# Scores of two blocks inside the first, and transpositions one pair later, in a fused attention loop

**Trace summary.** How to read it: one execution, slowest core, us unless ns; L and a number is a source line. 1 busy time by engine, 2 the same in 40 slices (tenths; PEclk the granted TensorE clock), 3 DMA queues, 4 the chain that set the end, 5 groups by cost and what they waited for, 6 DMA issues and landing times.

```text
span 4874.2 us, 55657 instructions
## 1 busy us (share of the span) xinstructions
PE 3561.9 (73%) x19664; PEld 2058.8 (42%) x19664; DVE 2350.7 (48%) x6160; ACT 1699.9 (35%) x3889; POOL 1015.6 (21%) x1193
## 2 busy tenths in 40 slices
PE   4666766766667676676667786878868777886877
PEld 2433434334334343343434443453534445453444
DVE  3454554534555445454454454535445463544444
ACT  1221322312324123142223435344443444344344
POOL 1021021210212102112123232313212231221221
PEclk8776777767767677687767788978879897987988
DMA  1100001001000010000001212121120212112021
GB/s 73 17 3 12 5 3 16 0 3 16 3 14 3 3 16 3 14 3 3 14 13 45 53 27 56 36 51 36 40 57 19 55 40 56 36 40 57 19 46 28
DMA packets 101266, 125.98 MB, mean 26 GB/s; under 512 B 23539, under 2 KB 88309, under 8 KB 100726
## 3 DMA queue, kind: packets, MB, share of 16 engines
q1 hardware_dynamic: 89462, 91.82, 9.3%
q0 software_dynamic: 11520, 30.44, 2.3%
HBM read 33.73 MB, written 4.19 MB: 8 GB/s over the span
## 4 chain that ended last, share of the span: by engine, by line
PE 57%; DVE 14%; ACT 10%; issue 6%; DMA 6%; POOL 3%; SPq 3%; POOLq 0%; DVEq 0%; ACTq 0%
PE banks L1719 6%; PE banks L1681 5%; PE banks L1670 4%; PE banks L1692 4%; PE banks L1707 3%; PE banks L1466 3%; PE banks L1654 2%; ACT e_raw_scores L798 2%; PE banks L1460 2%; PE banks L1655 2%; DMA b_key_parts<-arena 2%; PE banks L1519 2%; DMA e_mixed_odd<-e_raw_scores 2%; SPq L462 2%; PE banks L1507 2%
## 5 line engine op out<-in xcount | busy, mean ns | idle before, releaser
L1238 DVE TENSOR_TENSOR e_hidden<-banks,e_hidden_table 128x448 f32<-128x448 f32 (+15 forms) x512 | 354.6, 724 | 436.3 <-PE banks L1681 431.6
L804 ACT ACTIVATE e_hidden<-e_hidden 128x448 f32<-128x448 f32 (+15 forms) x512 | 317.3, 655 | 466.8 <-DVE e_hidden L1238 463.2
L489 POOL TENSOR_TENSOR rstd<-var_plus_eps,constants 128x4 f32<-128x4 f32 x64 | 65.2, 1019 | 1690.9 <-DVE var_plus_eps L952 1690.9
L1692 PE MATMUL banks<-e_hidden,weights_e 128*64 128x32 f32 (+15 forms) x2048 | 325.5, 446 | 0.4 <-DVE e_row_max L1247 0.4
L573 POOL TENSOR_TENSOR e_mixed_odd<-e_mixed_odd,weights_e 128x160 f32<-128x160 f32 (+7 forms) x256 | 195.4, 781 | 613.3 <-PE banks L1681 611.8
L573 POOL TENSOR_TENSOR e_mixed_even<-e_mixed_even,weights_e 128x32 f32<-128x32 f32 (+7 forms) x256 | 138.3, 552 | 767.9 <-PE banks L1681 764.9
L798 ACT ACTIVATE e_raw_scores<-banks 128x512 f32<-128x512 f32 (+3 forms) x512 | 194.5, 435 | 263.4 <-PE banks L1670 256.7
L1681 PE MATMUL banks<-e_mixed_odd,weights_e 64*128 64x256 f32 (+7 forms) x1024 | 197.9, 511 | 110.7 <-DMA e_mixed_odd<-e_raw_scores 110.3
L1670 PE MATMUL banks<-e_queries_keys 64*128 64x384 f32 (+3 forms) x1024 | 236.6, 560 | 56.5 <-ACT e_raw_scores L798 28.4
L1091 DVE TENSOR_REDUCE row_max<-banks 128x1 f32<-128x512 f32 (+3 forms) x512 | 216.4, 485 | 126.3 <-PE banks L1492 122.5
L1490 PE MATMUL banks<-b_key_parts,b_query_parts 128*128 128x512 bf16 (+3 forms) x512 | 162.0, 336 | 152.9 <-DMA b_key_parts<-arena 145.0
(11 more groups left out here) (297 smaller groups left out, 7669.7 us busy)
## 6 DMA issues: line engine op xcount, KB each, us to landing
e_projection_chunks<-w_proj_dram POOLq DMA_DIRECT2D x80, 256.0 KB, 3.1
e_mixed_odd<-e_raw_scores SPq DMA_DIRECT2D x32, 256.0 KB
e_mixed_odd<-e_raw_scores SPq DMA_DIRECT2D x32, 240.0 KB
e_mixed_odd<-e_raw_scores SPq DMA_DIRECT2D x32, 224.0 KB
e_mixed_odd<-e_raw_scores SPq DMA_DIRECT2D x32, 208.0 KB
e_mixed_even<-e_raw_scores SPq DMA_DIRECT2D x32, 192.0 KB
e_mixed_even<-e_raw_scores SPq DMA_DIRECT2D x32, 176.0 KB
e_mixed_even<-e_raw_scores SPq DMA_DIRECT2D x32, 160.0 KB
```

The lines of the kernel that those rows point to most:

```text
L804: A(hid, hid, ACT.Gelu).then_inc(e_gelu, 1)
L1238: V_.tensor_tensor(e_hidden[:, n % 4, :, 0:w], PS[:, k:k + 2, 0:w], e_hidden_table[:, :, at:at + w], ALU.add).then_inc(e_hadd, 1)
L1692: ins = mm(PS[at:at + 64, 4 + g % 2, 0:width(ib, g)], W["e_mix_back"][:, P * half + at:P * half + at + 64], e_hidden[:, n % 4, half, 0:wid ...
```

**Timings so far.**

| | us |
|---|---|
| median of 3 runs | 4884.57 (4883.22 to 4890.25) |
| profiled execution | 4876.04 |
| its span | 4874.2 |
| TensorE busy, share of the span | 3561.9 (73%) |
| VectorE busy | 2350.7 (48%) |
| ScalarE busy | 1699.9 (35%) |
| GpSimd busy | 1015.6 (21%) |

**Reference program.**

```python
qkv = jnp.dot(x, w_qkv); q, k, v = ...          # 16 heads of 64
q = _apply_rope(q, cos, sin); k = _apply_rope(k, cos, sin)
scores = jnp.einsum('bhid,bhjd->bhij', q, k) * scale
combined = jnp.concatenate([attn_t, kerple_t], axis=-1)      # heads last
hdn = jax.nn.gelu(jnp.dot(combined, w1) + b1, approximate=False)
refined = jnp.dot(hdn, w2) + b2
scores = scores + kerple[None] + refined                     # then causal mask
weights = jax.nn.softmax(scores, axis=-1)
out = jnp.einsum('bhij,bhjd->bhid', weights, v)
return jnp.dot(out, w_o)
```

**Modification.** Scores of block 1 and of block 2 are computed in the eight pairs of block 0, one pair of heads in each half; those of block 3 start in pair 2 of block 2 and end in pair 6. Block 0 lies elsewhere in its tile, so that block 2's layout can begin before block 0 has been transposed; its last six DMAs wait for that. The semaphores of the layouts are split into even and odd ones. Inside the blocks, transpositions move from pair 1 to pair 2, behind one more `back` and `mix`; the divisions are done together at the end of pair 1 and the copies in pair 2, the products with values in pair 3, the output projection in pair 4. The previous batch's final layer moves from block 0 into block 1. In `last_block`, rounds 12 to 15 of the projection (with other banks) and the next batch's first scores (with up to four bank pairs) run ahead of the transpositions; round 11 moves into block 3.

```diff
         def mixed_groups(ib):
-            return MIXED[ib % 2][:, 0:UNIT * (ib + 1)].rearrange("p (g j) -> p g j", g=GROUPS)
+            at = 2 * UNIT if ib == 0 else 0
+            return MIXED[ib % 2][:, at:at + UNIT * (ib + 1)].rearrange("p (g j) -> p g j", g=GROUPS)
...
+        def first_banks(b, pair):
+            if b == 0:
+                return ((6, 7), (4, 5))[pair % 2]
+            return ((0, 1), (2, 3), (6, 7), (4, 5))[pair % 4]
...
-            return {(0, 0): [0], (0, 1): [1], (3, 1): [2], (4, 0): [3], (4, 1): [4], (5, 0): [5], (5, 1): [6], (6, 0): [7],
-                    (6, 1): [8], (7, 0): [9], (7, 1): [10]}.get((p, after), [])
+            return {(0, 0): [0], (0, 1): [1], (1, 0): [2], (1, 1): [3], (3, 1): [4], (4, 1): [5], (5, 0): [6], (5, 1): [7],
+                    (6, 0): [8], (6, 1): [9], (7, 0): [10], (7, 1): [11]}.get((p, after), [])
         def scores_at(ib, p, after):
             if ib == 0:
-                return [2 * p + after] if p < 4 else []
-            return {(3, 1): [0], (4, 0): [1], (4, 1): [2], (5, 0): [3], (5, 1): [4], (6, 0): [5], (6, 1): [6], (7, 0): [7]}.get((p, after), [])
+                return [(1 + p // 4, 2 * (p % 4) + after)]
+            if ib == 2:
+                return [(3, j) for j in {(2, 1): [0], (3, 1): [1], (4, 1): [2, 3], (5, 0): [4], (5, 1): [5, 6],
+                                         (6, 0): [7]}.get((p, after), [])]
+            return []
...  layout, SyncE
                 for g in range(GROUPS):
+                    if ib == 2 and g == 10:
+                        sp.wait_ge(e_tp, turned(b, 1))
                     sp.dma_start(mixed(ib, g, 0, n[g]), ...
...  ScalarE
+            def exponentials(b, ib):
+                for q in range(4):
+                    exp_quarter(b, ib, q)
+            def copies(b, ib):
+                for q in range(4):
+                    odd_copies(b, ib, q)
...
             def last_block(b, next_scores):
-                softmax(b, 3)
+                exponentials(b, 3)
                 if next_scores:
                     for pair in range(8):
-                        raw_to_sbuf(b + 1, 0, pair, (6, 7) if pair % 2 == 0 else (4, 5))
+                        raw_to_sbuf(b + 1, 0, pair)
+                copies(b, 3)
...  VectorE, last_block
-                turn(11)
+                for i, banks in ((12, (6, 7)), (13, (0, 1)), (14, (2, 3)), (15, (6, 7))):
+                    if next_rounds:
+                        rope(b + 1, i, banks)
                 divide(b, 3, 0)
-                divide(b, 3, 1)
-                even_copies(b, 3, 0)
-                turn(12)
...
+                for q in range(3):
+                    divide(b, 3, q + 1)
+                    even_copies(b, 3, q)
                 even_copies(b, 3, 3)
...  VectorE, the blocks
-                if ib and p == 1:
-                    divide(b, ib - 1, 0)
-                    divide(b, ib - 1, 1)
-                    even_copies(b, ib - 1, 0)
...
+                if ib and p == 2:
+                    for q in range(4):
+                        even_copies(b, ib - 1, q)
...  (behind finish)
+                if ib and p == 1:
+                    for q in range(4):
+                        divide(b, ib - 1, q)
...  TensorE, last_block
+                pe.wait_ge(e_hadd, group(b, 3, 16))
+                if next_rounds:
+                    for i, banks in ((12, (6, 7)), (13, (0, 1)), (14, (2, 3)), (15, (6, 7))):
+                        if i in (12, 15):
+                            pe.wait_ge(e_rope, 16 * (b + 1) + (12 if i == 12 else 13))
+                        qk_round(b + 1, i, banks)
+                    first_scores(b + 1)
+                    pe.wait_ge(e_evac, group(b + 1, 0, 12))
+                pe.wait_ge(e_zero, 3 * (stage(b, 3) + 1))
                 for q in range(4):
-                    if next_rounds:
-                        pe.wait_ge(e_rope, 16 * (b + 1) + 11 + q)
-                        qk_round(b + 1, 11 + q)
...
                     turn(b, 3, q, (0, 1, 2, 3))
-                if next_rounds:
-                    pe.wait_ge(e_rope, 16 * (b + 1) + 15)
-                    qk_round(b + 1, 15)
-                    first_scores(b + 1)
...  TensorE, the blocks
-                if ib == 0 and p == 4 and b:
-                    pe.wait_ge(e_evac, group(b, 1, 16))
+                if ib == 1 and p == 0 and b:
+                    pe.wait_ge(e_evac, group(b, 2, 16))
                     late_layout(norm_out(b - 1))
-                if ib == 0 and p == 6 and b:
+                if ib == 1 and p == 1 and b:
                     late_linear(b - 1)
-                if ib and p == 1:
+                if ib and p == 2:
...
                     for q in range(4):
                         turn(b, ib - 1, q, (6, 7))
-                if ib and p == 2:
+                if ib and p == 3:
+                    if ib == 2:
+                        pe.wait_ge(e_evac, group(b, 3, 2))
                     times_v(b, ib - 1, 0, 6)
-                if ib and p == 3:
+                    times_v(b, ib - 1, 1, 7)
+                if ib and p == 4:
...
                     project_out(b, ib - 1, 6)
```

More of the change, by code:

```diff
@@ L316, in build @@
         e_vp, e_vs, e_sc, e_evac = sem("e_vp"), sem("e_vs"), sem("e_sc"), sem("e_evac")
-        e_dma = [sem(f"e_dma{q}") for q in range(4)]
+        e_dma = [[sem(f"e_dma_{name}{q}") for q in range(4)] for name in ("even", "odd")]
         e_zero = sem("e_zero")
@@ L355, in turned_half, with laid_out @@
             return 20 * b + ib * (ib + 1)
+        def laid_out(b, ib):
+            return 64 * (2 * b + ib // 2 + 1)
         def norm_in(b):
@@ L367, in chunk_columns @@
             return (2 * E_CHS + 512, 2 * E_CHS, 0, 512)[j]
+        def first_banks(b, pair):
+            if b == 0:
+                return ((6, 7), (4, 5))[pair % 2]
+            return ((0, 1), (2, 3), (6, 7), (4, 5))[pair % 4]
         def rounds_at(p, after):
-            return {(0, 0): [0], (0, 1): [1], (3, 1): [2], (4, 0): [3], (4, 1): [4], (5, 0): [5], (5, 1): [6], (6, 0): [7],
-                    (6, 1): [8], (7, 0): [9], (7, 1): [10]}.get((p, after), [])
+            return {(0, 0): [0], (0, 1): [1], (1, 0): [2], (1, 1): [3], (3, 1): [4], (4, 1): [5], (5, 0): [6], (5, 1): [7],
+                    (6, 0): [8], (6, 1): [9], (7, 0): [10], (7, 1): [11]}.get((p, after), [])
         def scores_at(ib, p, after):
             if ib == 0:
-                return [2 * p + after] if p < 4 else []
-            return {(3, 1): [0], (4, 0): [1], (4, 1): [2], (5, 0): [3], (5, 1): [4], (6, 0): [5], (6, 1): [6], (7, 0): [7]}.get((p, after), [])
-            at = T * (4 * (3 - g // 4) + g % 4)
-            return REGIONS[(ib + 1) % 2][:, at + lo:at + hi]
+                return [(1 + p // 4, 2 * (p % 4) + after)]
[3 more added lines that the diff above has]
+            return []
         Q_PARTS, K_PARTS = (0, 0, 1, 0, 2, 1), (0, 1, 0, 2, 0, 1)
@@ L455, in layout @@
                 sp.wait_ge(e_evac, group(b, ib, 16))
-                if ib >= 2:
-                    sp.wait_ge(e_tp, turned(b, ib - 1))
+                if ib == 3:
+                    sp.wait_ge(e_tp, turned(b, 2))
                 elif b:
-                    sp.wait_ge(e_tp, turned(b - 1, ib + 3))
+                    sp.wait_ge(e_tp, turned(b - 1, 4 if ib == 1 else 3))
                 n = [width(ib, g) for g in range(GROUPS)]
                 for g in range(GROUPS):
+                    if ib == 2 and g == 10:
+                        sp.wait_ge(e_tp, turned(b, 1))
                     sp.dma_start(mixed(ib, g, 0, n[g]),
-                                 raw_scores(ib)[QROWS * g:QROWS * (g + 1), :, 0:n[g]]).then_inc(e_dma[g // 4], 16)
+                                 raw_scores(ib)[QROWS * g:QROWS * (g + 1), :, 0:n[g]]).then_inc(e_dma[ib % 2][g // 4], 16)
             for b in range(B):
@@ L590, in _ @@
                 if b and ib == 0 and p == 0:
-                    for i in range(11, 16):
+                    load_chunk(b, 4)
+                    for i in range(12, 16):
                         add_round(b, i)
-                        if i == 11:
-                            load_chunk(b, 4)
                 for g in (2 * p, 2 * p + 1):
@@ L600, in _ @@
                     late_norm(norm_out(b - 1))
-                if ib == 1 and p == 0 and b:
+                if ib == 1 and p == 2 and b:
                     store_out(b - 1)
@@ L611, in _ @@
                     pool.dma_start(X2[(b + 1) % 2][:, :, :], middle[b + 1].rearrange("(t p) d -> p t d", p=P)).then_inc(l_loaded, 16)
-                if ib == 2 and p == 5 and b + 1 < B:
+                if ib == 2 and p == 4 and b + 1 < B:
                     late_norm(norm_in(b + 1))
@@ L619, in _ @@
                         zeros(b + 1, 0)
-                    if p == 5:
+                    if p == 2:
                         load_chunk(b + 1, 2)
-                    if p == 7:
+                    if p == 6:
```

(96 more changed lines are left out.)

13 lines of the change are left out of this document (removed).

**Outcome.** The kernel now needs 3.7% less time.

| | before | changed |
|---|---|---|
| median, us | 4883.9 (4 runs) | 4702.43 (4700.24 to 4706.2, 4 runs) |
| ratio to before | | 0.963, 95% interval 0.9611 to 0.9649 |
| profiled execution, us | 4876.04 | 4702.6 |
| its span, us | 4874.2 | 4700.8 |
| TensorE busy, us | 3561.9 | 3485.4 |

The kernel is 181 us faster. First the waits of TensorE in the second loop of the changed kernel (from 2480 us on; columns as in the earlier trace rows; L1679 is `mix`, L1705 the transpositions, L1668 the scores; L1268 divides, L1277 and L809 copy).

What follows compares the result with a forecast made beforehand. TensorE, in program order and least waited for, has gaps as the time to be had. Terms -10 - 3 - 11 - 4 + 3 = -25 us a batch, about -200 us, rounded a little down: 4690 us, between 4610 and 4800.

Steps and rivals of the forecast that it cites:

- the wait for the layouts of even blocks: Second loop, block two's layout: scores computed inside block zero leave it all of block one to land; whole 10 us a batch off.
- step on the transpositions: Inside blocks and last block: one more return and mix ahead halves transposition waits of 23 us a batch, 11 us off.
- clock term: TensorE's two clock levels: sixteen transpositions took 1.91 or 3.87 us, so fewer gaps should give 4 us a batch back.
- forecast of 3 us for block 3's layout: Block two's end: scores about one pair of groups sooner let mixes and returns run under the layout; 3 of 13.8 us go.
- price of 3 us for the fuller block 0: Block zero: sixteen pairs of scores go through one pair of banks at ScalarE's pace, adding 3 us a batch.
- way to slower: Transposition waits only move, block zero's added pairs cost 17 us, block two adds 5 us a batch: 4925 us; slower, chance 0.08.

**Why the prediction was right in the sum, and which terms were not.**

The forecast was 4690 us, 24 us off each of eight batches; measured were 4702 us, 23 us a batch. The direction and the size were right. The terms behind the sum were not all right, and their errors cancelled, which is luck. In the mean of seven batches of the traces, with the forecast's term in brackets, the wait for the layouts of even blocks gave 10.2 us (10), that for odd ones 3.0 (3), the waits of the transpositions 3.7 (11) and shorter matmuls 10.7 (4); the waits of the scores for ScalarE's copies took 4.5 (3). That adds up to the 23.1 us by which the batch became shorter.

The main cause of the gain is that the scores of block 2 leave block 1, so that block 2's layout lands before TensorE needs it. The forecast took off the whole wait, 10 us a batch, and that was right: 81.5 us of waiting for the even layouts disappeared. With those eight pairs of scores put back alone the kernel took 4770.6 us, 78 of the 181 us by the ratios to the kernel before beside each, and 69.1 us of that wait were back.

The step on the transpositions failed. It said that half of their waits, 11 us a batch, would go because one more `back` and `mix` came ahead. It also priced them too low, at 23 us: with the copies that stand under another tile's name they were 27.4 us. They went to 23.7: in the last block from 7.1 to 2.1, but inside the blocks up from 20.4 to 21.6. VectorE follows its program order, and with all four divisions ahead of the first copy a full PSUM bank waited for the last exponential and the last division; one such wait was 6.4 us. With VectorE's copies put between its divisions, and so ahead of the next `hidden`, and nothing else changed, these waits fell to 16.8 us a batch and the kernel took 4641.6 us, 52 us less than the change by the ratios to the kernel before (as all differences here). The shift still earned 32 us (with the transpositions put back into pair 1, and divisions and copies alternating on both engines, it took 4725.1 us). By the traces that came through TensorE's clock: with the shift its idle time inside the blocks was 2.7 us a batch larger, its busy time 5.4 us smaller.

The clock term was too small. It said 4 us for fewer gaps; the same matmuls were busy for 10.7 us a batch less, at a mean granted clock of 0.89 instead of 0.84. Block 2 shows how: behind the wait of 10.3 us its first mix took 2.29 us at a granted clock of 0.50, and without the wait it takes 1.24 us at 1.00. Sixteen transpositions take 1.9 us at the upper level and 3.9 at the lower one. The Trainium skill (TensorE: Matmul & The Clock Gate, "Part 1: The HAM clock gate") names two levels, 1.2 and 2.4 GHz, and the rows agree: the same group of transpositions takes one time or twice that. Busy time saved is not always time saved: with two waits of the kernel before filled by needless matmuls, the mix behind the first ran at the upper level and the kernel gained 22 us, but the next wait, for a division, grew from 2.6 to 3.9 us and the work behind it ran at the lower level again. How much of the 181 us the clock alone is worth stays open.

The forecast of 3 us for block 3's layout named the right wait, which fell from 13.5 to 10.7 us. Little of it reached the time: with those scores a pair later again the wait was 13.5 us and the kernel took 4703.7 us, 5 us more, with an uncertainty of 13, where 2.8 us in eight batches would be 22.

The forecast's price of 3 us for the fuller block 0 was near: the waits of the scores for ScalarE's copies rose there by 2.9 us a batch. The 4.5 us of the whole batch hold 2.3 us more, which the forecast's sum left out, for two pairs of block 3's scores sent as doubled pairs in block 2. The eight pairs themselves were right to be left out of the sum: with them put back, block 0 of one batch was 8.3 us shorter, and block 1 8.7 us longer besides the wait for the layout. Block 0 lost the previous batch's final layer to block 1, some 7 us of TensorE's time in one batch of the kernel before.

In the last block the reorder was worth 41 us, found by putting it back alone (4735.2 us). The four reversals add up to 41 + 78 + 32 + 5 = 156 of 181 us; the rest, the move of the final layer and what the parts do together, was not run by itself.

The way to slower that the forecast named was that the waits of the transpositions only move, and that each pair added to block 0 costs 0.93 us and a wait of 1.19, 17 us in all. The waits inside the blocks did rise, by 1.2 us a batch, but the last block's fell by 5.0; and the eight pairs made block 0 8.3 us longer, with waits of 0.4 to 0.5 us before most of them.

**What to carry to other kernels.**

Move the producer of a slow layout a whole stage ahead and look whether that wait vanishes; a wait that only shrinks may be paid back by what crowds the stage. When work is put later to hide a chain, look at the program order of every engine in that chain, since an engine that finishes all of one step before the first of the next holds the buffers between them. Read TensorE's idle and busy time apart, and over several batches, since one stage of one run came in lengths of 24 and 29 us with the clock: here 10.7 of 23.1 us a batch showed as shorter matmuls, and speeding up the work behind two waits without shortening the chain behind it gave 2.8 us a batch.

**What the runs showed of the hardware.**

TensorE's records covered 26.87 of 29.33 us of block 0 in one batch of the kernel before, and the granted clock there was 0.58; in another batch of the same run they covered 21.71 of 24.30 us of it at 0.74. With eight more pairs of scores in it, in the changed kernel, the clock of block 0 was 0.69 to 0.78. A stretch that looks busy in the records can run at the lower level for most of its time, and the same work can do so in one batch and not in the next.

ScalarE changes its function table twice for each block's exponentials. In the changed kernel, ahead of the first exponential and behind the last one of block 1:

```profile
3465.62 1.34 ACT L815 ACTIVATE e_hidden<-e_hidden 128x576 f32<-128x576 f32 x2 [0.92 <-DVE e_hidden L1247]
3466.98 1.28 ACT L821 ACT_TABLE_LOAD   x1
3468.27 0.43 ACT L821 ACTIVATE e_mixed_odd<-e_mixed_odd,e_minus_row_max 128x160 f32<-128x160 f32 x1
...
3475.62 1.28 ACT L815 ACT_TABLE_LOAD   x1
3476.92 1.26 ACT L815 ACTIVATE e_hidden<-e_hidden 128x576 f32<-128x576 f32 x2
```

Each takes 1.28 us, and the exponential or GELU behind it starts 0.01 to 0.02 us later. The Trainium skill (ScalarE: Activation LUTs, "What ACT_TABLE_LOAD costs") gives about 1.28 us for the load, which agrees, and about 1.38 us more for a drain at every switch, which these rows do not show: the GELU ahead of the first load ended 0.02 us before it.
